# GNN layer on sorted edges: extra edges split into three lists by how many a node has, two lists without a selection matrix, two steps in every round

## The diff under test

Extra edges are split in three lists: nodes with one extra edge, nodes with two, nodes with more. The lists are sized from the expected numbers (78, 11 and 4 windows for these inputs, 93 in all). In the first two lists a row of a window is a node; a window of the second list has 128 nodes with two edges each, gathers a second block of source rows and normalizes and adds it on VectorE. In both, the differences are transposed with the identity; the comparison, the count, its reciprocal and the transposed copy of the destinations are made for the third list alone, and the share of the mean is a constant (1/2, 2/3) otherwise. Each edge's place in its list comes from prefix sums. `planned` puts the windows into rounds, at most one begun in a round; every round does two steps, so the steps take 98 rounds. Weight folding and the rounds up to 0 are moved ahead of the flag and the branch.

```diff
+    ONES = MORE * math.exp(-MORE / N)
+    TWOS = ONES * MORE / N / 2
+    REST = max(MORE - ONES - 2 * TWOS, 0)
+    COUNTS = tuple(max(-(-int(n + 2 * math.sqrt(v)) // per), 1) for n, v, per in (
+        (ONES, ONES, WINDOW), (TWOS, TWOS, WINDOW), (REST, 3 * REST, STRIDE)))
+    PITCH = (WINDOW, 2 * WINDOW, STRIDE)
+    CAPS = tuple(n * pitch for n, pitch in zip(COUNTS, PITCH))
+    BASES = tuple(sum(CAPS[:i]) for i in range(3))
+    SLOPES = tuple((cap - spread) / C for cap, spread in zip(CAPS, SPREAD))
+    NW = sum(COUNTS)
+    ROWS = LANES * -(-(sum(CAPS) + WINDOW) // LANES)
...
-    def blocks_for(w):
-        return min(-(-(STRIDE * w + WINDOW + MARGIN) // (P - PER_BLOCK)), C)
-
-    def ready_step(w):
-        rows = PER_BLOCK * blocks_for(w) + MARGIN
-        return rows // GROUP if rows < N - GROUP else NG - 1
...
-    def first_steps():
...
-            if q > GATHER and later and all(ready_step(w) + 2 <= 2 * (w + GATHER) - len(singles) - 1 for w in later):
-                singles.append(q)
...
+    ROUNDS = NG // PAIR
     TAIL = ROUNDS + 1
-    LAST = max(ROUNDS + 2, NW + OUT + 1)
+    GROUP_ROUNDS = range(SCATTERS)
...
+        return PAIR * q
+    def groups_for(blocks):
+        return min(-(-blocks // QUOTA), SCATTERS)
+    def planned():
+        found = []
+        for kind in (ONE, TWO, MANY):
+            for j in range(COUNTS[kind - 1]):
+                end = PITCH[kind - 1] * j + (2 if kind == TWO else 1) * WINDOW
+                blocks = min(math.ceil(end / SLOPES[kind - 1]), C)
+                rows = PER_BLOCK * blocks + MARGIN
+                found.append((blocks, kind, j, rows // GROUP if rows < N - GROUP else NG - 1))
+        windows, q = [], GATHER - 1
+        for at, (blocks, kind, j, ready) in enumerate(sorted(found)):
+            q += 1
+            while (GROUP_ROUNDS[groups_for(blocks) - 1] >= q - GATHER + INDEX - 1
+                   or first_step(q) < min(ready + 3, NG)):
+                q += 1
+            windows.append(Window(at, NW, kind, j, q - GATHER, ready, blocks))
+        return windows
...
             def fast():
-                sp.wait_ge(s_pool0, 2)
-                sp.dma_start(dense[MORE:ROWS, :].rearrange("(a r) c -> a (r c)", a=1),
-                             tail_rec[0:1, :]).then_inc(s_tail, 16)
...
+            sp.wait_ge(s_pool0, 1)
+            sp.dma_start(dense.rearrange("(p r) c -> p (r c)", p=LANES), far_rows[:, :]).then_inc(s_tail, 16)
+            for q in range(FIRST, 0):
+                one_round(q)
...
                 gather(XA[:, w.slot(3), :], x[:, :], idx[:, 1:2], a_gx[w.slot(3)])
+                if w.kind == TWO:
+                    if w.nth:
+                        pool.wait_ge(a_w, w.nth)
+                    gather(G[:, 2 + w.slot(2), :], x[:, :], idx[:, 3:4], a_g2)
                 rows_stored(pool, b_ts, w)
-                gather(TA[:, w.slot(3), :], sums[0:min(GROUP * (ready_step(w.at) + 1), N), :], idx[:, 1:2],
+                gather(TA[:, w.slot(3), :], sums[0:min(GROUP * (w.ready + 1), N), :], idx[:, 1:2],
                        a_gt[w.slot(3)])
...
-            def records(i, ready):
-
-                dve.wait_ge(s_fieldp, ready)
-                return v.tensor_copy(REC[:, 0:C, i].rearrange("c (p q) -> c q p", q=QB),
-                                     FIELD_BANKS[i][0:P, 0:C].rearrange("c (q p) -> c q p", q=QB)).then_inc(s_rec, 1)
-
...
-            dve.wait_ge(s_small, 48)
-            v.tensor_scalar(gcol[:, :], gcol[:, :], 0.5, None, ALU.mult).then_inc(s_half, 1)
+            dve.wait_ge(s_equal, 1)
+            v.tensor_tensor(first_more[:, :], same_next[:, 0:C + 1], same_next[:, 1:C + 2], ALU.is_lt)
+            link(v.tensor_tensor(last_more[:, :], same_next[:, 2:C + 3], same_next[:, 3:C + 4], ALU.is_gt))
+            v.tensor_tensor(first_two[:, :], first_more[:, :], last_more[:, :], ALU.mult)
+            link(v.tensor_tensor(listed[:, 0, :], first_more[:, 1:C + 1], last_more[:, 0:C], ALU.mult))
+            link(v.tensor_tensor(listed[:, 1, :], first_two[:, 1:C + 1], first_two[:, 0:C], ALU.add))
+            v.tensor_tensor(one_or_two[:, :], listed[:, 0, :], listed[:, 1, :], ALU.add)
+            def counted_up(i):
+                return v.tensor_tensor_scan(seen[:, i, :], listed[:, i, :], listed[:, i, :], 0.0, ALU.add, ALU.bypass)
+            link(counted_up(0))
+            v.tensor_tensor(listed[:, 2, :], more[:, :], one_or_two[:, :], ALU.is_gt)
+            link(counted_up(1))
+            counted_up(2).then_inc(s_seen, 1)
+            v.tensor_tensor(f_a[:, :], e_next[:, :], e_d[:, :], ALU.subtract)
+            v.tensor_tensor(checks[:, 0:QB], e_d[:, 0:C:P], late[:, :], ALU.is_gt)
+            dve.wait_ge(s_seenp, 1)
+            link(v.tensor_tensor(shift[:, :], top[:, :], SEEN_BANK[0:P, 0:3], ALU.subtract))
+            for i in range(3):
+                v.scalar_tensor_tensor(out=place[:, i, :], in0=seen[:, i, :], scalar=shift[:, i:i + 1],
+                                       in1=listed[:, i, :], op0=ALU.add, op1=ALU.mult).then_inc(s_place, 1)
+            def violations_begun():
+                v.tensor_tensor(f_b[:, :], e_s[:, :], e_d[:, :], ALU.is_equal)
+                for i in range(3):
+                    v.scalar_tensor_tensor(out=checks[:, (i + 1) * QB:(i + 2) * QB], in0=seen[:, i, P - 1:C:P],
+                                           scalar=shift[:, i:i + 1], in1=limits[:, i, :], op0=ALU.add, op1=ALU.is_lt)
+                link(v.tensor_tensor(checks[:, 4 * QB:], shift[:, :], low[:, :], ALU.is_lt))
+                link(v.scalar_tensor_tensor(out=f_b[:, :], in0=f_a[:, :], scalar=1.0, in1=f_b[:, :],
+                                            op0=ALU.is_equal, op1=ALU.mult))
...
+            def flag_copied():
+                dve.wait_ge(s_flagp, 1)
+                v.tensor_copy(flag[:, :], FLAG_BANK[0:1, 0:1]).then_inc(s_flag, 1)
...
+            def second_source_added(w):
+                i = w.slot(2)
+                dve.wait_ge(a_zg, w.times(1, 1))
+                v.scalar_tensor_tensor(out=ZG[:, i, :], in0=G[:, 2 + i, :], scalar=g2[3][:, i:i + 1],
+                                       in1=ZG[:, i, :], op0=ALU.mult, op1=ALU.add).then_inc(a_w, 1)
...
+                if w.kind == MANY:
+                    dve.wait_ge(a_rc, w.nth + 1)
+                    share = RC[:, w.nth % 2:w.nth % 2 + 1]
+                else:
+                    share = -1 / 2 if w.kind == ONE else -2 / 3
                 if w.plus(-2).exists():
                     dve.wait_ge(a_out, w.plus(-2).times(1, 1))
                 dve.wait_ge(a_z, w.times(1, 1))
-                v.scalar_tensor_tensor(out=YA[:, w.slot(2), :], in0=PA[:, :], scalar=RC[:, w.slot(2):w.slot(2) + 1],
+                v.scalar_tensor_tensor(out=YA[:, w.slot(2), :], in0=PA[:, :], scalar=share,
                                        in1=TA[:, w.slot(3), 0:D], op0=ALU.mult, op1=ALU.add).then_inc(a_t1, 1)
...
                 def selected():
                     if ending.exists():
-                        scale_of(ya, ending, a_ysd, a_yrs, a_ynm)
+                        scale_of(ya, ending, a_ysd, a_yrs, a_ynm, ending.times(1, 1))
+                    if selecting.kind == MANY:
+                        same_dst(selecting)
+                    if selecting.kind == TWO:
+                        second_source_added(selecting)
                     if selecting.exists():
-                        same_dst(selecting)
                         minus_difference(selecting)
+                    if selecting.kind == MANY:
                         counted(selecting)
                 def counts_inverted():
-                    if selecting.exists():
+                    if selecting.kind == MANY:
                         minus_one_more(selecting)
                         rcount(selecting)
...
                     return
+                if q == 0:
+                    step_b(first, None, flag_copied, None, None, None, None)
                 else:
                     step_b(first, None, sources_scaled, None, selected, None, counts_inverted)
                 step_b(second, total, None, low_parts_of_window, rectified_window, next_source_stats, window_ends)
+            weights_summed()
+            for q in range(FIRST, -1):
+                one_round(q)
+            gamma_halved()
+            violations_begun()
+            for q in range(-1, 1):
+                one_round(q)
             def fast():
-                weights_summed()
-                for q in range(FIRST, LAST):
+                for q in range(1, LAST):
                     one_round(q)
...
+            def records(i):
+                act.wait_ge(s_fieldp, i + 1)
+                a.activation(REC[:, 0:C, i].rearrange("c (p q) -> c q p", q=QB),
+                             FIELD_BANKS[i][0:P, 0:C].rearrange("c (q p) -> c q p", q=QB),
+                             ACT.Identity).then_inc(s_rec, 1)
+            for i in range(3):
+                records(i)
...
```

(143 more changed lines are left out.)

206 lines of the change are left out of this document (112 added, 94 removed).

## The computation

```python
def layer(x, src, dst, W_l, b_l, W_r, gamma, beta):
    h = layer_norm(x) * gamma + beta
    summed = segment_sum(h[src], dst)               # self loop included
    mean = summed / maximum(count(dst), 1)[:, None]
    out = relu(mean @ W_l.T + b_l + h @ W_r.T)
    return out + x

result = layernorm(x + layer(x, src, dst, ...))
```

## The kernel as it stood

| | |
|---|---|
| time, median of 3 | 1753.58 us (1753.37 to 1755.39) |
| the profiled execution | 1756.05 us, its span 1754.3 us |
| busy: PE, DVE, ACT, POOL | 97%, 95%, 74%, 62% |
| mean granted TensorE clock | 0.990 |
| chain that ended last | PE 86%, DVE 8%, issue 3%, ACT 2% |
| DMA, mean over the span | 417.25 MB, 238 GB/s |
| on VectorE, for each window: `same_dst` comparison, count | 351 ns, 279 ns |

### One profiled run, no edit

The page is one execution under the profiler, slowest core; times in us unless marked ns, Lnnn a source line. Parts: engine busy times, 40 slices in busy tenths (PEclk is TensorE's granted clock), DMA queues, the critical chain, the costliest instruction groups (busy, mean ns, idle before and its releaser), DMA issues.

```text
span 1754.3 us, 32796 instructions
## 1 busy us (share of the span) xinstructions
PE 1698.5 (97%) x8516; PEld 1397.3 (80%) x8516; DVE 1661.0 (95%) x4724; ACT 1293.7 (74%) x2201; POOL 1080.8 (62%) x1209
## 2 busy tenths in 40 slices
PE   6999999999999999999999999999999999999994
PEld 4888888788887888788887888878888788878873
DVE  6899999999999999999999999999999999999995
ACT  3777777777777787777777787777777777777763
POOL 3667676676676676576675776766676676332232
PEclk8999999999999999999999999999999999999997
DMA  3798888788888788788888878888888888777752
GB/s 132 195 276 240 247 244 258 239 235 266 235 254 245 239 251 251 238 241 260 243 253 247 244 247 253 231 247 257 237 256 248 242 250 250 246 245 246 242 207 78
DMA packets 150725, 417.25 MB, mean 238 GB/s; under 512 B 48244, under 2 KB 48494, under 8 KB 150536
## 3 DMA queue, kind: packets, MB, share of 16 engines
q1 hardware_dynamic: 100710, 311.49, 56.4%
q0 software_dynamic: 48768, 103.63, 21.4%
q10 hardware_dynamic: 1058, 0.01, 0.0%
HBM read 185.84 MB, written 233.42 MB: 239 GB/s over the span
## 4 chain that ended last, share of the span: by engine, by line
PE 86%; DVE 8%; issue 3%; ACT 2%; DMA 0%; DVEq 0%; POOLq 0%; SPq 0%; ACTq 0%
PE pT L1274 9%; PE pR L1210 9%; PE pR L1211 9%; PE pR L1214 9%; PE pL L1214 9%; PE pL L1210 9%; PE pL L1211 9%; PE pA L1210 5%; PE pA L1211 5%; PE pA L1315 5%; PE pA L1214 5%; DVE z_T_lo L680 2%; DVE y_rows L665 1%; DVE xst_bn L676 1%; DVE yst_bn L671 1%
## 5 line engine op out<-in xcount | busy, mean ns | idle before, releaser
L469 POOL DMA_INDIRECT dense_edges<-rec_stage x504 | 606.6, 1203 | 208.9 <-issue 115.9
L1035 ACT ACTIVATE z_rows<-x_rows,xst_rs_nm 128x511 f32<-128x511 f32 x392 | 296.5, 804 | 168.8 <-DVE xst_rs_nm L647 166.8
L1210 PE MATMUL pL<-ws_hi,z_T_hi 128*128 128x512 f32 x784 | 318.0, 406 | 0.5 <-ACT z_T_hi L1051 0.3
L1210 PE MATMUL pR<-ws_hi,z_T_hi 128*128 128x512 f32 x784 | 317.9, 406 | 0.0
L1211 PE MATMUL pL<-ws_lo,z_T_hi 128*128 128x512 f32 x784 | 309.2, 394 | 0.0
L1211 PE MATMUL pR<-ws_lo,z_T_hi 128*128 128x512 f32 x784 | 309.2, 394 | 0.0
L1035 ACT ACTIVATE out_rows<-y_rows,yst_rs_nm 128x512 f32<-128x512 f32 x392 | 296.7, 807 | 0.0
L671 DVE BATCH_NORM_STATS2 yst_bn<-y_rows 128x6 f32<-128x512 f32 x392 | 270.6, 690 | 6.8
L676 DVE BATCH_NORM_STATS2 xst_bn<-x_rows 128x6 f32<-128x512 f32 x392 | 264.3, 674 | 0.2 <-issue 0.2
L680 DVE TENSOR_TENSOR z_T_lo<-pT,z_T_hi 128x1024 fp32r<-128x1024 f32 x196 | 237.4, 1211 | 3.0 <-ACT z_T_hi L1051 3.0
L481 POOL DMA_INDIRECT dst_rows<-in_x,edge_idx x102 | 102.4, 1004 | 201.6 <-DVE ya_rows L801 186.2
(11 more groups left out here) (140 smaller groups left out, 3168.5 us busy)
## 6 DMA issues: line engine op xcount, KB each, us to landing
pass_b_sums<-sums SPq DMA_DIRECT2D x196, 514.0 KB
x_rows<-in_x SPq DMA_DIRECT2D x196, 512.0 KB
result<-out_rows SPq DMA_DIRECT2D x196, 512.0 KB
dense_edges<-rec_stage POOLq DMA_INDIRECT x504
edge_idx<-dense_edges SPq DMA_DIRECT2D x102, 1.5 KB
src_rows<-in_x,edge_idx POOLq DMA_INDIRECT x102
dst_rows<-in_x,edge_idx POOLq DMA_INDIRECT x102, 4.1
dst_sums<-pass_b_sums,edge_idx POOLq DMA_INDIRECT x102, 4.7
```

Source lines behind the costliest of these rows:

```text
L469: pool.indirect_dma_start(out=dense[:, :], out_offset=bass.IndirectOffsetOnAxis(ap=STG[:, u, j, 3:4], axis=0), in_=STG[:, u, j, 0:3], in_o ...
L1035: return a.activation(to, rows, ACT.Identity, bias=st[4][:, slot, t:t + 1], scale=st[3][:, slot, t:t + 1])
L1210: m_.matmul(bank, chunk(hi, k), w_hi[:, k, :], start=start and k == K_ORDER[0], stop=False)
```

## Expected

TensorE was taken to set the pace, with VectorE close behind. From 1753.6 us, 95 (35 for fewer windows, 60 for cheaper ones) came off and 4 (tail), 4 (second list) and 5 (start) came back: 1672 us, between 1652 and 1696.

## On the chip

The edit saved 4.4% of the run time.

| | before | after |
|---|---|---|
| time, median | 1753.65 us (1753.37 to 1755.39) | 1677.86 us (1673.93 to 1678.85) |
| ratio of the times, 95% interval | | 0.9563 [0.9551, 0.9574] |
| span of the profiled execution | 1754.3 us | 1677.0 us |

The kernel became 75.8 us faster, 5.9 us less than forecast. The page after: span, busy times and chain, and the group of the windows' gather of destination rows (`dst_rows`).

The account below looks back on a forecast made before the run.

Parts of the forecast that it names:

- One such window saves TensorE 0.67 us: First two lists, 89 windows: four transposes for eight matmuls save 0.57 us, the destinations' transpose 0.10; 60 us together.
- TensorE sets the pace and keeps the lead: Mid kernel: TensorE busy 198.42 of 200 us, VectorE 194.69; VectorE loses about 1 us a window, more than TensorE's 0.67.
- The forecast's rival: Transfers or waits between engines hold rounds at 16.85 us or more; about 1765 us; slower was given 0.04.
- Nine windows fewer give 35 us: Among the steps: each window costs TensorE 3.87 us, so 9 fewer save 35 us.
- the forecast's 7.8 us for such a window: After the last step: four windows instead of three, each 7.8 us there and not 3.87, so 4 us come back.
- Single-step rounds going away is no work saved: Among the steps: the steps stay at 196, so the end of single-step rounds was credited with no gain.
- put their cost at 4 us: Second list, 11 windows: VectorE gains about 2 us of work in each; 4 us lost in all.
- forecast 5: Start: more VectorE work before the weights are summed and later branches, against earlier first row loads; 5 us lost.

## Looking back

### Why the prediction was right, and where its steps missed

The time fell from 1753.65 to 1677.86 us; the forecast was 1672 us, with 1652 to 1696 as the range. The sign and the mechanism (TensorE's work left the time) were right. That the number is only 5.9 us off is in part luck: a gain of 11.6 us and a loss of 9.9 us, both not forecast, nearly cancel.

**The main cause is the cheaper window of the first two lists.** With the whole selection (matmuls with `same_dst`, comparison, count, its inverse, transposed destinations) put back in every window, and all else of the change kept, the kernel took 1735.77 us, a ratio of 0.9904 [0.9888, 0.9921] to before: about 60 of the 76 us come back. By the rounds' lengths, some 10 of these 60 arise only because in that kernel the second list's windows carry the selection and the second source at once (two rounds of 17.86 and 17.61 us, where a full one is 16.77). What is left, about 17 us, is the net of the smaller number of windows, the new plan of rounds, the second source and the longer start.

**"One such window saves TensorE 0.67 us" was right in sum and wrong in its parts.** A full round of two steps and one window went from 16.85 to 16.16 us, 0.69 less. The forecast put 0.57 on four transposes in place of eight matmuls, from a row of 0.97 us. With only these matmuls put back (against the identity) they took 0.89 us where the transposes take 0.43, and the round grew by 0.45. The transposed copy of the destinations is the forecast's 0.10 (944.92 to 945.03 in the timeline of TensorE before). The rest, some 0.14, is not separated by a run; 0.08 of it lies in the row of eight, which takes 0.97 us with the selection matrix and 0.89 with the identity. The Trainium skill ("FP8 and Floating Point Precision", TensorE Precision Notes) says that true float32 takes four passes through the array. The rows agree: four 128-column products in 0.89 us, 0.22 each, are four times 128 columns at 2.4 GHz (0.21 us, an estimate).

**"TensorE sets the pace and keeps the lead" holds only just.** The forecast let VectorE lose about 1 us a window, a sum of recorded lengths, which overlap. Its busy time in a full round fell by 0.77 us (16.43 of 16.85 us to 15.66 of 16.17), hardly more than TensorE's 0.69, and about 0.50 us of room is left. With VectorE work alone put back, enough to raise its busy time by 0.43 us a round, the kernel took 1700.3 us, 23 us over the kernel after, and a full round took 16.36 us with VectorE busy 16.09 of it. Putting back the matmuls alone cost 28 us, not 89 x 0.45 = 40, because in rounds beside one without a window, and in those of the second list, TensorE already waited for VectorE. The reliefs of both engines were needed: with either one's work put back, a good part of the 60 us was gone.

**The forecast's rival did not come true.** By it the transfers or the order of waits would hold a round at 16.85 us. A full round took 16.16 us, and the DMA share among the steps went from 0.81 to 0.83.

**"Nine windows fewer give 35 us" holds as a price, if counted by stage.** A window costs 16.85 - 12.92 = 3.93 us among the steps of the kernel before, near the forecast's 3.87. Ten windows left that stage, 39 us, and one more came to the tail. The tail grew by 8.1 us, near the forecast's 7.8 us for such a window. Whether the windows of the tail also gained the 0.67 us each that the forecast credited to them, no run settles.

**"Single-step rounds going away is no work saved" failed as a step.** The kernel before has eight such rounds, with one step and a window's stages. It is true of the work, but in seven of them TensorE waited 1.6 to 1.9 us for the total of the window ahead. With these rounds made double in the kernel before, the stretch of the steps fell by 27.3 us, of which 15.7 are the four windows that moved to the tail: 11.6 us were theirs. (The tail grew by 28.4 us, so that kernel's time stayed the same, 1755.07 beside 1753.03 us.) The forecast had 0.

**Rounds without a window were missed.** The new plan leaves six among the steps. The round behind one took 17.89 us instead of 16.16: TensorE waited there 0.80 us for the difference of the next window. VectorE had itself waited 1.0 us for a product in the round without a window (until 894.94) and then worked without a wait over 0.1 us up to that difference. Three rounds around one take 16.08 + 15.14 + 15.67 = 46.89 us, where two full ones and an empty one would be 45.24: six x 1.65 = 9.9 us. This is read from the trace; no run filled the rounds. The forecast had 0. It nearly cancels the term before, by luck.

**The second list cost 10 us, not 4.** With the second source's gather, statistics and addition left out the kernel took 1667.55 us, 10 us less, 7.9 of them among the steps. The forecast named 2 us of VectorE work in each of 11 windows and put their cost at 4 us without a sum; VectorE's room was about 0.50 us a round. Which part of the second source costs the time is open.

**The start cost 5.9 us, forecast 5.** The first copy of a product came at 51.94 instead of 46.04 us. The figure is loose: another kernel with the start of the kernel before had that copy at 43.59 us, with a shorter stretch at the lower clock (3.3 instead of 10.2 us). Leaving the validity check out of it brought that copy to 48.14 us in a profile, and no gain in time that can be told. How the loss splits is open.

The account of the steps, from the rounds' lengths: a window costs 3.93 us before and in the third list, and 16.16 - 12.92 = 3.24 us in the first two; with 97 windows among the steps before, and 84 and 3 after, that is 97 x 3.93 - (84 x 3.24 + 3 x 3.93) = 97; single-step rounds 11.6; against them 9.9 and 7.9. That is 91 us; measured, 1651.60 - 1560.28 = 91.3. With 5.9 and 8.1 us lost at the ends, 77.3 us between the two profiled spans.

### What to carry to other kernels

Where two engines are both over 95% busy, the gain of taking work from one is capped by the other: ask what the change takes from each, and expect putting back either half alone to cost less than that half's own sum. How close the second engine is, is read from its idle time in one round and not from a sum of recorded lengths, as records overlap. Price a round by its measured length with and without the piece, not by the engine's busy time, as this also holds waits that a single row doesn't show. In a pipeline with items of unequal length, look at the rounds on either side of an empty or a heavier one: 1.65 and 0.8 us were lost at each here, 17.8 us together, more than the 14.0 us of the tail and the start.

### What the runs showed of the hardware

- The same turn of four 128x128 float32 tiles took 0.43 us as transposes and 0.89 us as matmuls with the identity, and the profile records them as four and as eight instructions.
- Five small VectorE instructions were recorded with 0.35, 0.28, 0.12, 0.15 and 0.13 us and held up the next start by 0.26, 0.19, 0.04, 0.07 and 0.05 us: 0.61 us of the 1.04.
- TensorE's granted clock fell to its lower level in the start, just after TensorE had begun again behind a wait of 3.0 us. In the kernel after it was 1.00 from 41.0 to 43.4 us, 0.50 from 43.5 to 50.2, and 1.00 from 50.3 on. These lines (timeline of TensorE) start 0.42 us apart, and from 50.25 on 0.24 us apart:

```profile
49.40 0.63 PE L1354 MATMUL pL<-ws_hi,z_T_hi 128*128 128x512 f32 x1
49.82 0.59 PE L1355 MATMUL pL<-ws_lo,z_T_hi 128*128 128x512 f32 x1
50.25 0.40 PE L1354 MATMUL pL<-ws_hi,z_T_hi 128*128 128x512 f32 x1
50.49 0.40 PE L1355 MATMUL pL<-ws_lo,z_T_hi 128*128 128x512 f32 x1
```

  With that wait gone the low stretch came 4.3 us earlier (0.50 from 39.2 to 42.5 us) and did not vanish. The Trainium skill ("TensorE: Matmul & The Clock Gate", Wait — 56ns, not 53.3ns?) gives 426.7 ns from start to start for 512 columns at the lower clock and 215.7 ns at the upper. The first agrees with the rows; at the upper clock this kernel's matmuls, with a weight load for each, start 0.23 us apart.
